# A fused attention and feed-forward kernel: the norm of the next x, unit 1's masks, the opening and group 0 in another order

## The diff under test

- The fills of the opening (`FIRST_NAMES`) and of group 0 (`ZERO_SLOTS`) stand in another order: the weights q are made ahead of bq and the weights v behind bt and bv; group 0 has v0 and v1 first, k2 and k3 in unit 5, all of Wf in units 6 and 7.
- Of the four loads of the interference matrices ScalarE's queue issues two ahead of Wk; the loads of c and the weights no longer wait for them, nor the biases for Wk. The mixing matrix is made with two VectorE operations, not eight.
- The first k mask of VectorE and the first masks of GpSimd are made in parts as k and q come; unit 0's scores wait for half of the heads only. GpSimd permutes all of Wo (VectorE did half).
- For the next x, unit 7 holds the statistics, unit 0 of the next group the root and unit 1 the apply; before, these were units 4, 6 and 7.
- In units 1 ScalarE's masks stand behind the exponential of unit 1 and the high parts of unit 2's first slot, not ahead of these high parts.

```diff
@@ -59,7 +59,7 @@
-    FIRST_NAMES = ("bq", "c0", "c1", "k0", "k1", "k2", "k3", "x0", "x1", "ag", "bv", "q0", "bt", "q1")
+    FIRST_NAMES = ("c0", "c1", "bq", "k0", "k1", "k2", "k3", "x0", "x1", "ag", "bt", "bv", "q0", "q1")
...
@@ -68,8 +68,8 @@
              (("v0",), ("c0", "o1"), ("x1", "k0"), ("k1",), ("h0", "h1"), ("k2",), ("f0", "f1"), ("f3",)))
-    ZERO_SLOTS = ((("Wo0", "Wo1"), ("Wo2", "Wo3"), ("x0", "x1"), (), ("c0", "c1"), ("Wf0",), ("Wf1",), ("k3",)),
-                  (("v0",), ("v1",), ("q0",), ("q1",), ("k0",), ("k1",), ("k2",), ("Wf2", "Wf3")))
+    ZERO_SLOTS = ((("v0",), ("v1",), ("c0", "x0"), ("q0",), ("q1",), ("k2",), ("Wf0", "Wf1"), ("Wf2", "Wf3")),
+                  (("Wo0", "Wo1"), ("Wo2", "Wo3"), ("c1", "x1"), ("k0",), ("k1",), ("k3",), (), ()))
...
@@ -337,16 +340,18 @@
 
+        def load_inter(queue, h):
+
+            queue.dma_start(inter_raw[h * DK * M:h * DK * M + M], inter.rearrange("(k h) i j -> h i k j", h=HB)[h])\
+                .then_inc(inter_loaded, 16)
+
         @block.sync
         def _(sp):
             sp.sem_inc(y_stored, 16)
             sp.wait_ge(inter_zeroed, 1)
-            for h in range(HB):
-
-                sp.dma_start(inter_raw[h * DK * M:h * DK * M + M], inter.rearrange("(k h) i j -> h i k j", h=HB)[h])\
-                    .then_inc(inter_loaded, 16)
+            for h in range(2):
+                load_inter(sp, h)
             sp.dma_start(amp_sb[:], amp.rearrange("(a n) -> a n", a=1).broadcast_to([P, 1])).then_inc(inter_loaded, 16)
-            sp.wait_ge(w_loaded["k"], 16)
             for w, b_ in enumerate((bq, bk, bv)):
                 sp.dma_start(bcol[:, w, :], b_.rearrange("(c p) -> p c", p=P),
                              allow_slow_non_contiguous=True).then_inc(bias_loaded, 16)
...
@@ -421,19 +426,32 @@
 
-            def before_rounds(fills, step):
-                for bank, count in BEFORE.last_drained(fills):
-                    pool.wait_ge(bank_drained[bank], count)
-                step(0, 0)
+            FIRST_HALF, SECOND_HALF = slice(0, KC // 2), slice(KC // 2, KC)
+
+            def begin_k(*names, kbs):
+                for name in names:
+                    pool.wait_ge(bank_drained[BEFORE.bank(name)], BEFORE.drained(name))
+                nc.gpsimd.tensor_tensor(k_top[0][:, kbs], k_sb[0][:, kbs, 0:S].unsqueeze(2).broadcast_to([P, KC // 2, M, S]),
+                                        chan_mask[:].unsqueeze(1).unsqueeze(3).broadcast_to([P, KC // 2, M, S]), ALU.mult)
+
+            def begin_q(name, kbs):
+                pool.wait_ge(bank_drained[BEFORE.bank(name)], BEFORE.drained(name))
+                return nc.gpsimd.tensor_tensor(q_top[0][:, kbs], q_sb[0][:, kbs, 0:S].unsqueeze(2)
+                                               .broadcast_to([P, KC // 2, 2, S]),
+                                               par_mask[:].unsqueeze(1).unsqueeze(3).broadcast_to([P, KC // 2, 2, S]),
+                                               ALU.mult)
 
             pool.wait_ge(mask_made, 3)
-            before_rounds(QK[2:], round_k)
+            begin_k("k0", "k1", kbs=FIRST_HALF)
+            begin_k("k2", "k3", kbs=SECOND_HALF)
+            for f in range(2):
+                permute_wo(pool, nc.gpsimd, f).then_inc(wo_permuted, 1)
+            begin_q("q0", FIRST_HALF).then_inc(half_rounded, 1)
+            pool.wait_ge(weight_done, 3 * KC)
+            nc.gpsimd.memset(v_blk[:], 0.0).then_inc(tiles_zeroed, 1)
+            begin_q("q1", SECOND_HALF).then_inc(rounded, 1)
             pool.wait_ge(row_loaded, 16 * 3)
             make_xbo(0, 0)
-            permute_wo(pool, nc.gpsimd, 1).then_inc(wo_permuted, 1)
-            before_rounds(QK[:2], round_q)
-            pool.wait_ge(weight_done, 3 * KC)
-            nc.gpsimd.memset(v_blk[:], 0.0).then_inc(tiles_zeroed, 1)
 
...
@@ -473,8 +491,11 @@
             for n, w in (("k", wk), ("q", wq), ("v", wv), ("o", wo), ("f", wf)):
-                if n == "q":
-                    act.wait_ge(inter_loaded, 16 * (HB + 1))
+                if n == "k":
+                    act.wait_ge(inter_zeroed, 1)
+                    for h in range(2, HB):
+                        load_inter(act, h)
+                elif n == "q":
                     act.dma_start(c_sb[:], c_t[0]).then_inc(c_loaded, 16)
...
@@ -537,10 +558,11 @@
 
             weight_his(0, "k")
             for name in BEFORE.names:
-                if name == "k0":
+                if name == "bq":
                     weight_his(1, "q")
+                elif name == "k0":
                     act.wait_ge(bank_drained[BEFORE.bank("bq")], BEFORE.drained("bq"))
-                elif name == "ag":
+                elif name == "q0":
                     weight_his(2, "v")
...
@@ -589,7 +611,11 @@
                 g = it.g
                 for u in range(UG):
-                    for name in it.slots[0][u] + it.slots[1][u]:
+                    for name in it.slots[0][u]:
+                        do_fill(it, name)
+                    if u == 2:
+                        masks(it, 1)
+                    for name in it.slots[1][u]:
                         do_fill(it, name)
                     act.wait_ge(shifted_done, g * UG + (u + 1))
...
@@ -599,7 +625,8 @@
                     if not first:
                         pu = (u - 1) % UG
                         turn_out(g * UG + u, pu % 2, pu // 2)
-                    masks(it, u)
+                    if u != 1:
+                        masks(it, u)
 
             run_groups(iteration)
...
@@ -675,14 +702,11 @@
             dve.wait_ge(mix_step, 2)
             dve.wait_ge(mask_made, 3)
 
-            for kb in range(KC):
-                nc.vector.tensor_tensor(mix[:, kb, :].rearrange("p (g m) -> p g m", m=M),
-                                        group_of[:].unsqueeze(2).broadcast_to([P, P // M, M]),
-                                        inter_sb[:, kb, :].unsqueeze(1).broadcast_to([P, P // M, M]), ALU.mult)\
-                    .then_inc(mix_step, 1)
-            dve.wait_ge(mix_step, 2 + KC)
-            for kb in range(KC):
-                nc.vector.tensor_tensor(mix[:, kb, :], mix[:, kb, :], ident[:], ALU.add).then_inc(mix_made, 1)
+            nc.vector.tensor_tensor(mix.rearrange("p c (g m) -> p c g m", m=M),
+                                    group_of[:].unsqueeze(1).unsqueeze(3).broadcast_to([P, KC, P // M, M]),
+                                    inter_sb[:].unsqueeze(2).broadcast_to([P, KC, P // M, M]), ALU.mult).then_inc(mix_step, 1)
+            dve.wait_ge(mix_step, 3)
+            nc.vector.tensor_tensor(mix, mix, ident[:].unsqueeze(1).broadcast_to([P, KC, P]), ALU.add).then_inc(mix_made, 1)
             dve.wait_ge(tiles_zeroed, 3)
 
...
@@ -709,14 +733,19 @@
 
-            def mask_qk(b, par):
+            def mask_k(b, par):
 
                 toks = slice(b * S, (b + 1) * S)
                 nc.vector.tensor_tensor(k_chan[b % 2], k_sb[par][:, :, toks].unsqueeze(2).broadcast_to([P, KC, M, S]),
                                         chan_mask[:].unsqueeze(1).unsqueeze(3).broadcast_to([P, KC, M, S]), ALU.mult)
-                nc.vector.tensor_tensor(q_par[b % 2], q_sb[par][:, :, toks].unsqueeze(2).broadcast_to([P, KC, 2, S]),
-                                        par_mask[:].unsqueeze(1).unsqueeze(3).broadcast_to([P, KC, 2, S]), ALU.mult)\
-                    .then_inc(masked, 1)
+
+            def mask_q(name, kbs):
+
+                dve.wait_ge(bank_drained[BEFORE.bank(name)], BEFORE.drained(name))
+                return nc.vector.tensor_tensor(q_par[0][:, kbs], q_sb[0][:, kbs, 0:S].unsqueeze(2)
+                                               .broadcast_to([P, KC // 2, 2, S]),
+                                               par_mask[:].unsqueeze(1).unsqueeze(3).broadcast_to([P, KC // 2, 2, S]),
+                                               ALU.mult)
 
             def v_evac(j):
...
@@ -826,18 +855,19 @@
             weight_los(1, "q")
             do_fill(BEFORE, "x0")
             do_fill(BEFORE, "x1")
+            do_fill(BEFORE, "bt")
             do_fill(BEFORE, "bv")
             weight_los(2, "v")
-            do_fill(BEFORE, "bt")
-            permute_wo(dve, nc.vector, 0).then_inc(wo_permuted, 1)
+            for bank, count in BEFORE.last_drained(QK[2:]):
+                dve.wait_ge(bank_drained[bank], count)
+            mask_k(0, 0)
             dve.wait_ge(bank_drained[BEFORE.bank("bv")], BEFORE.drained("bv"))
             dve.wait_ge(row_loaded, 16 * 3)
             dve.wait_ge(ones_made, 2)
 
 
-            for bank, count in BEFORE.last_drained(QK):
-                dve.wait_ge(bank_drained[bank], count)
-            mask_qk(0, 0)
+            mask_q("q0", slice(0, KC // 2)).then_inc(half_masked, 1)
+            mask_q("q1", slice(KC // 2, KC)).then_inc(masked, 1)
 
...
@@ -888,14 +918,19 @@
                     ln_apply(1, g - 1, x1, hn)
-                elif u == 4 and g + 2 < NG:
+                elif u == 7 and g + 2 < NG:
```

(37 more changed lines are left out.)

## What the kernel has to compute

```
def interfere(t):                      # t: b, heads, s, d=8, m=4
    return t + 0.1 * amp[0] * einsum('bhsdi,hij->bhsdj', t, interference)
q, k, v = (interfere(proj(t, W, bias)) for t in (layernorm(x), ctx, ctx))
scores  = einsum('bhqdm,bhkdm->bhqkm', q, k) / sqrt(8)     # one map for each of the 4 m
out     = einsum('bhqkm,bhkdm->bhqdm', softmax(scores, axis=3), v)
x = x + reshape(out) @ Wo.T + bo
h = layernorm(x)                       # feed-forward with a routed low-rank part
route = softmax(h @ gate_w.T + gate_b), top 1 of the ranks (8, 16, 32, 64)
x = x + h @ W.T + b + route_weight * (h @ A[:r].T @ B[:, :r].T)
```

## Baseline

| | |
|---|---|
| median of 3 runs | 573.83 us (573.62 to 576.66) |
| profiled execution, and its span | 576.17 us, 574.4 us |
| TensorE busy (matmul) | 505.4 us, 88% |
| VectorE, ScalarE, GpSimd busy | 438.4 (76%), 230.6 (40%), 139.3 us (24%) |
| TensorE busy from 0 to 30, 30 to 60, 60 to 80, 80 to 100 us | 20.67, 24.68, 15.67, 16.21 us |
| TensorE busy from 189 to 252 us (63 us, about one group) | 58.67 us |
| TensorE busy from 504 to 575 us | 50.96 us |
| chain of waits, by engine | PE 64%, DVE 23%, ACT 7%, DMA 3% |

### Its profile

How to read it: one execution, slowest core, us unless ns; L and a number is a source line. 1 busy time by engine, 2 the same in 40 slices (tenths; PEclk the granted TensorE clock), 3 DMA queues, 4 the chain that set the end, 5 groups by cost and what they waited for, 6 DMA issues and landing times.

```text
span 574.4 us, 16084 instructions
## 1 busy us (share of the span) xinstructions
PE 505.4 (88%) x7018; PEld 440.8 (77%) x7018; DVE 438.4 (76%) x1077; ACT 230.6 (40%) x478; POOL 139.3 (24%) x115
## 2 busy tenths in 40 slices
PE   3978788899989998999989998999899999869857
PEld 3976677779877888778977887778887998658746
DVE  3767776878987898788877889779877886696753
ACT  1542345345532553346324562255424553442311
POOL 0057020433120704060302503070404322140010
PEclk9997989999999999999989999999989999987997
DMA  6910020011010200120010100020010001000000
GB/s 201 339 38 3 1 74 2 2 39 38 2 39 1 76 1 3 38 75 2 2 39 12 64 2 22 18 75 2 2 38 2 1 3 39 1 2 1 33 6 37
DMA packets 12637, 19.78 MB, mean 34 GB/s; under 512 B 3540, under 2 KB 3540, under 8 KB 12568
## 3 DMA queue, kind: packets, MB, share of 16 engines
q1 hardware_dynamic: 9384, 12.47, 6.5%
q10 hardware_dynamic: 3184, 6.29, 3.1%
HBM read 14.57 MB, written 4.19 MB: 33 GB/s over the span
## 4 chain that ended last, share of the span: by engine, by line
PE 64%; DVE 23%; ACT 7%; DMA 3%; issue 2%; SPq 0%; DVEq 0%
PE fill L976 37%; PE s_exp L1163 8%; PE o_ps L1104 4%; PE s_exp L1160 3%; PE o_ps L1111 3%; DVE top L905 3%; ACT prob L595 3%; DVE v_blk L729 3%; DVE half_vr L639 2%; DVE rden L851 2%; PE turn L1142 2%; DVE rstd L641 2%; DMA bcol<-in_L_xattn_bv_dram 2%; PE fill L1064 2%; DVE st L618 2%
## 5 line engine op out<-in xcount | busy, mean ns | idle before, releaser
L595 ACT ACTIVATE prob<-s_exp 128x1024 f32<-128x1024 f32 x64 | 65.8, 1029 | 193.5 <-PE s_exp L1163 193.5
L411 POOL TENSOR_TENSOR k_top<-qk,chan_mask 128x1024 fp32r<-128x1024 f32 x32 | 60.7, 1895 | 210.4 <-ACT qk L501 176.3
L905 DVE TENSOR_REDUCE top<-s_max 128x16 f32<-128x1024 f32 x64 | 77.9, 1216 | 18.0 <-PE s_max L1126 17.6
L1163 PE MATMUL s_exp<-qk_masked 64*128 64x128 f32 x1024 | 73.4, 284 | 0.0
L451 POOL TENSOR_TENSOR x_y<-x_y,bf_row 128x512 f32<-128x512 f32 x16 | 20.1, 1282 | 200.6 <-DVE x_y L805 200.6
L1163 PEld LDWEIGHTS s_exp<-qk_masked 64*128 64x128 f32 x1024 | 64.7, 194 | 0.0
L851 DVE RECIPROCAL rden<-o_ps 128x128 f32<-128x128 f32 x64 | 61.3, 958 | 3.7 <-PE o_ps L1111 1.7
L501 ACT ACTIVATE qk<-fill,bqk 128x256 f32<-128x256 f32 x64 | 28.5, 471 | 69.5 <-PE fill L976 69.5
L566 ACT ACTIVATE qk_masked<-qk,chan_mask 128x256 f32<-128x256 f32 x124 | 55.6, 500 | 0.0
L1104 PE MATMUL o_ps<-prob,ones 128*32 128x128 f32 x1024 | 41.7, 281 | 5.1 <-ACT prob L595 3.8
L1111 PE MATMUL o_ps<-prob,v_blk 128*32 128x64 f32 x2048 | 40.8, 220 | 0.0
(11 more groups left out here) (181 smaller groups left out, 1251.6 us busy)
## 6 DMA issues: line engine op xcount, KB each, us to landing
c_in<-in_ctx_dram SPq DMA_DIRECT2D x7, 512.0 KB, 3.6
x_in<-in_x_dram SPq DMA_DIRECT2D x7, 512.0 KB, 3.5
out_dram<-x_y SPq DMA_DIRECT2D x7, 512.0 KB, 2.8
qk<-in_L_xattn_Wk_dram ACTq DMA_DIRECT2D x1, 1024.0 KB, 5.5
qk_masked<-in_L_xattn_Wq_dram ACTq DMA_DIRECT2D x1, 1024.0 KB, 7.7
v_blk<-in_L_xattn_Wv_dram ACTq DMA_DIRECT2D x1, 1024.0 KB, 12.1
hT_xbo<-in_L_xattn_Wo_dram ACTq DMA_DIRECT2D x1, 1024.0 KB, 14.6
x_y<-in_L_ffn_W_dram ACTq DMA_DIRECT2D x1, 1024.0 KB, 19.0
```

The lines of the kernel that those rows point to most:

```text
L411: nc.gpsimd.tensor_tensor(k_top[b % 2][:], k_sb[par][:, :, toks].unsqueeze(2).broadcast_to([P, KC, M, S]), chan_mask[:].unsqueeze(1).unsqu ...
L595: nc.scalar.activation(prob[:].rearrange("p a b c n -> p (a b c n)"), s_exp[:].rearrange("p a b c n -> p (a b c n)"), ACT.Exp, scale=SCALE)\
L905: nc.vector.tensor_reduce(top[:, :, 0:2 * M], s_max[:].rearrange("p r k m s -> p r (k m) s"), AX.X, ALU.max)\
L1163: last = mm(s_exp[:, r, kbl, mp, :], k_chan[b % 2][rows, kb, 2 * mp:2 * mp + 2].rearrange("p m s -> p (m s)"), q_par[b % 2][rows, kb].rear ...
```

## Expected

TensorE was taken as the bound in groups 1 to 6, busy over nine tenths of the time. Gains of 8.5 + 4 + 4 + 1.5 = 18, less 2 us, made 16 us: 558 us, range 551 to 566.

## Measured

Run time went down by 4.9%.

The changed kernel takes 546.01 us (median, 545.68 to 548.74) against 573.89 us: a ratio of 0.951, interval 0.948 to 0.955, 27.9 us less. The forecast was 558 us, with 566 and 551 as its bounds.

A forecast was written before the change was run, and what follows sets the result against it.

The forecast's parts named there:

- Where TensorE waited: Groups 1 to 6: the turn of the maxima waited 11.0 us for VectorE's reduction, behind the norm in units 4 and 6.
- VectorE has slack in units 7, 0 and 1: Where the norm moves, VectorE's next result is wanted only after a 3 us product.
- 10 of 11 us gone, 1.5 us of new waits: Moving the norm removes 10 of the 11.0 us of waits for the maxima and adds 1.5 us of new ones.
- 2 us more off for gains that meet the next wait: Whole sum: 2 us taken off the 18 us of gains, since some would only meet the next wait.
- The price taken for a longer unit 0: Slower case: the root in unit 0 delays the shift and the scores by 2 us in each of six groups.
- The low part of c1: Second transpose of x: without unit 1's masks ahead, cT_lo starts near 188.9, not 189.60; 0.7 us per wait, 4 us in six groups.
- The opening: Before the first reduction: earlier biases, k mask during q, fewer matrix operations, half the heads; reduction at about 40.5 us, 4 us gained.
- The late biases: Opening: the biases were asked for late, 8.9 us until bq could run.
- Group 0, 1.5 us net: Group 0: same work, three units lose their long product, three carry two; of some 12 us of waits 1.5 us goes.
- The fear of short units: Slower case, group 0: three short units idle on the chain of maxima, 2 us each.
- the way to slower: Short units, a delayed unit 0, no opening gain: 18 us of cost against 12.5 us gains, 579 us; slower by over 0.5%: 0.03.
- an opening that gains nothing: Slower case, opening: no gain, since Wk is asked for later.

## Looking back

### Why the prediction was right in direction and too small

The forecast was 16 us less; it was 27.9 us less. The main cause of the outcome is the norm of the next x, moved out of the units where VectorE's reduction of the maxima stood behind it: put back alone it cost 18.0 us (564.0 us), and made alone in the old kernel it gave 16.0 us (558.2 us).

- **Where TensorE waited, and that VectorE has slack in units 7, 0 and 1:** right. Of 11.0 us of waits for the maxima between 120 and 480 us nothing was left.
- **10 of 11 us gone, 1.5 us of new waits, and 2 us more off for gains that meet the next wait:** this step failed, by caution that no row bore: 6.5 us were counted and 12 came. In groups 1 to 5 every 0.35 us from unit 4 to 5 and every 2.0 us from unit 6 to 7 came back whole, 12 us in five groups, and no step grew by more than 0.1 us. The price taken for a longer unit 0 was not paid: the root hides there under a 3 us product. It is also shorter, as it no longer meets GpSimd's masks, which had stretched two of its steps by 2.4 us.
- **The low part of c1, 0.7 us in each of six groups:** right in mechanism and close in size. It was 0.82 us each, 5 us; VectorE's step before it (`oT_lo`, 0.83 us) is what holds it now. With the masks put back the six groups lost just that in the trace, and the kernel took 552.4 us.
- **The opening, 4 us, with the first reduction at 40.5 us:** somewhat too small. The reduction began at 39.25 us (44.51 before), 5.3 us earlier, and the first turn 4.5 us earlier. The size varies: in three kernels with the old opening the first scores began at 42.9, 45.3 and 43.6 us, in four with the new one at 37.9 to 38.5. The late biases are a part of that: the first product with them waited 0.4 us in the trace of before and 2.3 and 2.0 us in the two others, not the 8.9 us that their transfer took, since TensorE worked on Wk meanwhile. How much each edit of the opening gave is not shown, but for one: waiting for all heads brought a 2.0 us wait. That kernel took 551.4 us, 5.4 more, and the rest of this stands where nothing was changed, for the most part where TensorE ran at the slower pace.
- **Group 0, 1.5 us net:** a term that was sized too small; the group lost 4.5 us in the traces. With its old order back alone the kernel took 549.7 us and that group 2.5 us more; with the norm put back alone its step from unit 6 to 7 took 2.0 us more. The fear of short units was sound in kind (2.6 us of idling in unit 6), but the waits for v0 and the low part of c1 (3.1, 1.9 and 1.4 us in the kernel with the old order) weighed more.
- **The clock was left out of the sum:** the second failed step, a term put at nothing. In the traced execution of before the granted clock fell to the 1.2 GHz level twice in the middle, which cost 1.5 us each, 0.7 to 0.9 us behind a turn of unit 7 that had waited 1.93 us. With the norm alone put back two such stretches came, in groups 0 and 1, worth 3.2 and 1.5 us; in all six traces with the norm moved there was none from 100 to 480 us. In these traces a wait so cost more than its length. The Trainium skill (TensorE: Matmul & The Clock Gate, What's actually happening) says that the throttled clock is the default and activity releases it; the traces agree in that the stretches stood there only in the kernels where the turn waits. Most of these waits (7 of 11 in two traces) had no stretch behind them, so when one comes is left open. The last group gave 1.6 us more by a shorter stretch at the low level, which no edit explains. The traced execution of before was 2.3 us above its median, so that not all of this is in the 27.9 us.

Term by term, forecast and traces: the norm 6.5 and 12, the low part of c1 4 and 5, the opening 4 and 4.5, group 0 1.5 and 4.5, the clock 0 and 3.0 in the middle and 1.6 at the end. That is 16 and 30.5 us, of which the medians have 27.9.

Of the way to slower (short units, a late shift in unit 0, an opening that gains nothing) only the first part came about: in units 6 and 7 of group 0 TensorE idled 2.6 and 1.1 us behind the shift, in a group that still lost 4.5 us. Units 0 of groups 1 to 6 kept their 8.59 us.

### What to carry to other kernels

Where one engine is busy nine tenths of the time and the trace names each of its waits, follow the same step from group to group: here a wait whose cause moved under a long product came back whole, and a discount for "the next wait" needs a row that shows one. Count the work of all engines in the place that a short chain is moved to, and from: small steps with both inputs in SBUF were stretched up to elevenfold beside GpSimd's masks. Look at the granted clock behind each recurring wait of TensorE, as part of the price may stand there.

### What the runs showed of the hardware that was not expected

- A VectorE step on 128 x 2 elements took 1.75 us in place of 0.16 us, up to the end of a GpSimd multiplication.
- A wait of 1.9 to 2.0 us in a stream that is else 94% busy was followed by 3.4 to 6.8 us at the 1.2 GHz level, in 4 of 11 cases. The 2.6 us wait of the changed kernel that ends at 89.23 us was followed by one too, from 89.8 to 93.2 us.
- In two executions with the same instructions before it, the first product of q began 1.45 us apart. Wk was there only 0.2 us later, but the first 32 matrix instructions on it took 6.5 us and not 5.25: they started 0.21 us apart, half the later pace, up to 14.15 us in the one and up to 11.4 us in the other. The views give the clock as 1.00 there, but its first record in the traces begins at 14.16 and 11.31 us; ahead of that the pace of the instructions shows more than the column.
